# Linear attention in a decoder kernel: key and value bias as a TensorE product, with ScalarE reading the bank

### What is the reference?

```python
def _fm(t):
    return jax.nn.elu(t) + 1.0            # = min(exp(t), 1) + relu(t)
# x = layernorm(stream), 32 sequences of 64 tokens, 16 heads of 8
q = _fm((x @ wq + bq).reshape(B, N, H, Dh))
k = _fm((x @ wk + bk).reshape(B, N, H, Dh))
v = (x @ wv + bv).reshape(B, N, H, Dh)
kv = jnp.einsum('bnhd,bnhe->bhde', k, v)
z = 1.0 / (jnp.einsum('bnhd,bhd->bnh', q, k.sum(axis=1)) + 1e-06)
out = jnp.einsum('bnhd,bhde,bnh->bnhe', q, kv, z).reshape(B, N, D) @ wo + bo
x = x + out
```

### What was edited?

TensorE adds the bias to the bank itself: after the product of the tile with the weights it accumulates a second product, a row of ones [1, 128] by the bias row [1, 256], into the same 256 columns. VectorE's bias step is gone. ScalarE takes exp and relu of the keys from bank 2 and, as a fifth step, copies the values from bank 2 to `kvb`. The projection of a tile now waits until ScalarE has made all four parts of the tile before it and copied its values. Before it waited for the query parts and for VectorE's bias step.

```diff
@@ buffers @@
-        den = twice("den", [P, H0], at=w1)
+        den, ones_row = twice("den", [P, H0], at=w1), sb("ones_row", [1, P], at=w1)
@@ def pool_first @@
             filled.on(POOL.memset(neghalf[:], -0.5))
+            filled.on(POOL.memset(ones_row[:], 1.0))
@@ def lin_project @@
             if n > 0:
-                PE.wait_ge(parts_made, 4 * n - 2)
+                PE.wait_ge(parts_made, 4 * n)
                 PE.wait_ge(biased, n)
             PE.matmul(bank[1][:, 0:P], wq0[:], hT[u][:], start=True, stop=True).then_inc(q_made, 1)
-            PE.matmul(bank[2][:, 0:2 * D], hT[u][:], wkv0[:], start=True, stop=True).then_inc(kv_made, 1)
+            PE.matmul(bank[2][:, 0:2 * D], hT[u][:], wkv0[:], start=True, stop=False)
+            PE.matmul(bank[2][:, 0:2 * D], ones_row[:], bkv0[0:1, :], start=False, stop=True).then_inc(kv_made, 1)
@@ VectorE @@
-        def lin_bias(n):
-            u = n % 2
-            DVE.wait_ge(kv_made, n + 1)
-            if n == 0:
-                DVE.wait_ge(first_ld.sem, first_ld.n)
-            if n > 1:
-                DVE.wait_ge(parts_made, 4 * (n - 1))
-                DVE.wait_ge(sums_made, 2 * n - 2)
-            DVE.tensor_tensor(kvb[u][:, 0:2 * D], bank[2][:, 0:2 * D], bkv0[:], ALU.add).then_inc(biased, 1)
@@ def vector_linear @@
-                run(lin_bias, m - 2)
@@ def lin_exps @@
-            ACTE.wait_ge(biased, n + 1)
-            ACTE.activation(k_exps[u][:], kvb[u][:, 0:D], ACT.Exp).then_inc(parts_made, 1)
-            ACTE.activation(k_pos[u][:], kvb[u][:, 0:D], ACT.Relu).then_inc(parts_made, 1)
+            ACTE.wait_ge(kv_made, n + 1)
+            ACTE.activation(k_exps[u][:], bank[2][:, 0:D], ACT.Exp).then_inc(parts_made, 1)
+            ACTE.activation(k_pos[u][:], bank[2][:, 0:D], ACT.Relu).then_inc(parts_made, 1)
+            if n > 1:
+                ACTE.wait_ge(sums_made, 2 * n - 2)
+            ACTE.activation(kvb[u][:, D:2 * D], bank[2][:, D:2 * D], ACT.Copy).then_inc(biased, 1)
```

More of the change, by code:

```diff
@@ L333, in norm_move @@
             ACTE.activation(dst.bitcast(F32R) if z.rounds else dst, z.turn, ACT.Copy).then_inc(z.moved, 1)
-        zeroed = 3
+        zeroed = 4
         x_cuts = (0, 2, 6, T)
```

### What does the profiler show before the change?

The page is one execution under the profiler, slowest core; times in us unless marked ns, Lnnn a source line. Parts: engine busy times, 40 slices in busy tenths (PEclk is TensorE's granted clock), DMA queues, the critical chain, the costliest instruction groups (busy, mean ns, idle before and its releaser), DMA issues.

```text
span 723.3 us, 20275 instructions
## 1 busy us (share of the span) xinstructions
PE 626.2 (87%) x6543; PEld 493.3 (68%) x6543; DVE 450.8 (62%) x1687; ACT 340.0 (47%) x814; POOL 285.3 (39%) x512
## 2 busy tenths in 40 slices
PE   5996999998469999996789999899977899999980
PEld 3665877777259999985568878687855566666660
DVE  5987899999324444433655667655756566665665
ACT  3644666656236666653445544352332244444440
POOL 3414655564422222213522122430715555555551
PEclk9999999999869999996999999999999899999995
DMA  8491000000099999917930000000112233333325
GB/s 208 89 326 34 22 22 18 18 19 16 1 176 135 162 160 140 154 24 204 372 126 1 2 1 3 16 16 1 48 38 62 64 80 86 81 83 85 80 73 182
DMA packets 86166, 61.96 MB, mean 86 GB/s; under 512 B 21056, under 2 KB 75968, under 8 KB 85936
## 3 DMA queue, kind: packets, MB, share of 16 engines
q1 hardware_dynamic: 81584, 54.01, 37.9%
q0 software_dynamic: 2528, 5.20, 2.0%
q10 hardware_dynamic: 1952, 1.45, 0.7%
HBM read 37.42 MB, written 23.22 MB: 84 GB/s over the span
## 4 chain that ended last, share of the span: by engine, by line
PE 51%; DVE 17%; issue 17%; POOL 8%; ACT 3%; DMA 3%; DVEq 1%; POOLq 0%; ACTq 0%; SPq 0%
PE banks L954 6%; PE banks L1846 5%; PE banks L1864 5%; PE banks L1847 5%; PE banks L946 3%; PE banks L1856 3%; POOL routed_rows L1768 3%; DVE top L756 2%; DVE pr L758 2%; PE banks L1313 2%; DVE tot L768 2%; POOL rstd L314 2%; DVE h L321 2%; PE banks L937 2%; PE banks L939 2%
## 5 line engine op out<-in xcount | busy, mean ns | idle before, releaser
L314 POOL TENSOR_TENSOR rstd<-ve,neghalf 128x1 f32<-128x1 f32 x80 | 44.9, 562 | 172.0 <-DVE ve L308 172.0
L1993 POOL DMA_INDIRECT answers<-yn,answer_at x47 | 49.2, 1047 | 65.9 <-DVE yn L1957 64.4
L1864 PEld LDWEIGHTS banks<-narrow_mem,ghid 128*128 128x128 f32 x376 | 50.3, 196 | 30.9 <-issue 30.8
L1106 DVE TENSOR_TENSOR YT<-YT,banks 128x64 f32 x104 | 23.0, 221 | 70.2 <-PE banks L962 62.7
L1313 PE MATMUL banks<-wpo,ghid 128*128 128x128 f32 x512 | 64.8, 280 | 0.0
L1931 DVE TENSOR_TENSOR ghid<-ghid,banks 128x512 f32<-128x512 f32 x47 | 32.3, 687 | 50.8 <-PE banks L1847 50.8
L1140 POOL CAST zx<-HT 128x128 fp32r x104 | 28.4, 297 | 86.5 <-PE banks L939 78.1
L1690 ACT ACTIVATE ghid<-banks 128x512 f32<-128x512 f32 x64 | 38.3, 598 | 50.8 <-PE banks L1302 47.6
L1313 PEld LDWEIGHTS banks<-wpo,ghid 128*128 128x128 f32 x512 | 60.5, 193 | 2.0 <-issue 0.5
L1864 PE MATMUL banks<-narrow_mem,ghid 128*128 x376 | 51.4, 281 | 8.5 <-DVE yn L1949 7.7
L321 DVE TENSOR_SCALAR h<-X,mv,rstd 128x128 f32<-128x128 f32 x80 | 41.7, 533 | 24.4 <-POOL rstd L314 23.5
(11 more groups left out here) (279 smaller groups left out, 1620.3 us busy)
## 6 DMA issues: line engine op xcount, KB each, us to landing
routed_rows<-pad_row SPq DMA_DIRECT2D x1, 16576.5 KB, 116.1
w<-in_L_ffn_W SPq DMA_DIRECT2D x2, 4096.0 KB, 27.0
gb<-in_gamma_beta SPq DMA_DIRECT2D x47, 128.0 KB, 3.2
xg<-routed_rows SPq DMA_DIRECT2D x47, 64.5 KB
narrow_mem<-in_L_ffn_Wa SPq DMA_DIRECT2D x1, 2048.0 KB, 12.1
wpi<-in_proj_inT SPq DMA_DIRECT2D x1, 1024.0 KB, 18.3
ctxT<-in_ctxT SPq DMA_DIRECT2D x32, 32.0 KB, 2.2
ctxd<-in_ctx SPq DMA_DIRECT2D x32, 32.0 KB, 2.2
```

Source lines behind the costliest of these rows:

```text
L314: POOL.tensor_tensor(z.rstd[n % 2][:], z.ve[n % 2][:], neghalf[:, 0:1], ALU.pow).then_inc(z.root, 1)
L1864: m = PE.matmul(bank[5][:, 0:D], prodT[n % 2][:, c, :], narrow_mem[:, bass.ds(e + c * D, D)], start=(c == 0), stop=(c == C1 - 1))
L1993: POOL.indirect_dma_start(a["answers"], bass.IndirectOffsetOnAxis(ap=answer_at[n % ANSWERS][:, 0:1], axis=0), yn[n % ANSWERS][:], None).th ...
```

### What were the times without the change?

| | before |
|---|---|
| median of 3 runs | 728.74 us (726.47 to 729.27) |
| profiled execution, its own time | 724.64 us |
| its span | 723.3 us |
| busy over the span | PE 87%, DVE 62%, ACT 47%, POOL 39% |
| 24 to 30 us, of 6.00 us | PE busy 5.63, PE weight loads 3.81, DVE 6.00, ACT 4.05, POOL 2.64 |
| 36 to 42 us, of 6.00 us | PE busy 5.63, PE weight loads 3.81, DVE 6.00, ACT 3.98, POOL 2.90 |
| granted TensorE clock in both stretches | 1.00 |
| one product of 256 columns for keys and values (L412) | 2 records, 415 ns each, overlapping |
| one bias instruction of VectorE (L471) | 418 ns, 16 of them |
| one copy of 128 columns by ScalarE from a bank (L333) | 272 ns |

### Faster or slower?

Run time went up by 4.8%.

| | before | changed |
|---|---|---|
| median of 4 runs | 728.10 us | 761.22 us (756.44 to 764.77) |
| profiled execution, its own time | 724.64 us | 756.44 us |
| its span | 723.3 us | 755.1 us |
| first projection (tile 0) | 8.34 us | 8.51 us |
| projection of tile 9 | 30.05 us | 50.42 us |

The ratio is 1.0485, with a 95% interval of 1.0437 to 1.0534: slower by nearly 5%, three times the predicted loss. Of the 31.8 us between the two spans, 28.8 us are there when the cross attention begins.

A forecast was written before the change was run, and what follows sets the result against it. The prediction took a longer loop through TensorE and ScalarE to pace the linear attention: 11 x 0.84 = 9.2 us, plus about 0.8 at both ends, all reaching the end: 728.7 + 10 = 738.7 us, within 733.5 to 743.

The forecast's parts named there:

- a longer loop: Linear attention, iterations 7 to 17: next projection waits for ScalarE's last copy; 3.22 us against 2.38, 9.2 us in all.
- The unloading of VectorE: Linear attention: without its 0.41 us bias instruction VectorE could run at about 2.0 us a tile, but the loop sets the pace.
- the rival that VectorE keeps the pace: Linear attention: TensorE and ScalarE hide their new work; 11 tiles less 0.33 us, 725 us; faster by over 0.5%: 0.03.
- The step that failed: TensorE in the linear attention: bias product has as many columns as the key and value projection, so costs 0.43 us.
- the fill: Start of the linear attention, before the loop holds: paced by the normalisation, should hardly move.

The follow-up runs named there:

- the loop opened: Changed kernel, but ScalarE makes the key and query parts and value copy ahead of its move of the output transpose: 751.94 us, ratio 1.0382.

### Why was the prediction wrong?

**What it said.** It forecast 738.7 us (733.5 to 743), a loss of 10 us; the kernel took 761.22. It argued that the change moves the pace of the linear attention from VectorE to a longer loop: projection, output transpose, ScalarE's move, its four parts and the new copy of the values, next projection. It put the loop at 3.22 us a tile against 2.38. It held that TensorE pays 0.43 us for the bias product, as for the projection of the same 256 columns. And it left all of TensorE's other products at their old cost.

**The direction was right, and the loop exists.** With ScalarE's part alone (no bias product, so no bias of keys and values) the pace was 2.70 us a tile and the kernel took 730.63 us, ratio 1.0072 (1.0036 to 1.0108). In the changed kernel the loop set the pace only for the last tiles, once TensorE ran at full rate; there it had the forecast members and took 3.52 us, and ScalarE's share of it was 1.72 us against 1.81 forecast: the last three of its five steps came 0.15 and 0.16 us apart instead of 0.25, and from the start of the value copy to the next projection it was 0.42 us, not 0.33. The unloading of VectorE brought no gain, as forecast. (In the rival that VectorE keeps the pace, the forecast took 0.33 us a tile where its own 2.38 and 2.0 give 0.38; that moves the rival's 725 us by about half a microsecond.) But this loop is the smaller part of the loss, so the right direction says little for the sum.

**The step that failed: the product was priced by its columns alone.** It contracts over one row. The prediction treated that as if it had 128 rows, and this shape is the main cause of the loss: 18.6 of the 28.8 us lost by the start of the cross attention. With the same bias product contracted over 128 rows (1/128 times 128 equal rows), and nothing else changed, the kernel took 739.34 us, ratio 1.0188 (1.0111 to 1.0265), where the one-row product gives 1.0485 (1.0437 to 1.0534). By that ratio it would take some 742 us beside the 728.1 of before, inside the forecast range. By the start of the cross attention it had lost 10.2 us, where the forecast had 10, and a tile took 3.13 us where the forecast had 3.22. That the totals agree so closely is partly luck: 2.0 us of the 10.2 were lost in the fill, which the forecast put at nothing.

**What one row costs, first: two stops a tile.** The weight load of the one-row product and the one behind it each stand still for 0.33 us at full rate, 0.65 at half rate. With 128 rows they run on under the product in front. From projection to output transpose it is 1.80 us with one row and 1.42 with 128; a tile takes 3.52 against 3.13 us. The Trainium skill says in "TensorEngine Tiling (Array Packing)", Key Properties, that a change of tiling mode drains TensorE. The stops fit that, with 0.33 us at each change to and from one row and none with 128 rows, but no trace names the mode.

**Second, and more: TensorE's low rate lasts through most of the stage.** In the changed kernel the unchanged projection of 256 columns took 0.85 us up to 51.7 us and 0.43 behind it; before the change it was fast from about 14 us. The prediction held that the fill, the first five tiles, would hardly move, as the normalisation paces it. With TensorE at half rate it did move: the projection of the sixth tile began 8.7 us later than before (28.91 against 20.25). At the low rate TensorE alone needed 5.24 us a tile, so it was busy 8.00 of 8.00 us and neither ScalarE's loop nor VectorE mattered. With the one-row product alone, ScalarE and VectorE working in the old order, the rise came at 40.9 us in the profiled run and the kernel took 754.71 us (runs of 747.09 to 763.43) against 724.83. With the loop opened and the one-row product kept, it took 751.94 us, ratio 1.0382 (1.0319 to 1.0445). So the low rate follows the product and not the loop. The Trainium skill says in "TensorE: Matmul & The Clock Gate", Part 1, that TensorE starts at 1.2 GHz and that activity lifts it to 2.4. The traces agree that it starts there. They also show that TensorE can be shown as wholly busy, 8.00 of 8.00 us from 20 to 28 us, with the one-row product in each tile, and stay there up to 51.7 us.

**The sum, by the start of the cross attention.** In one profile of each kernel it began at 57.0 us before, at 61.4 with ScalarE's part alone, at 67.3 with the product of 128 rows as well, and at 85.8 with the product of one row: 4.4 us for the loop, 5.8 for the product as such, 18.6 for its single row. Another 3.0 us were lost behind that point, where the first two groups of 16 query products took 3.68 and 3.80 us instead of 2.06. Part of that comes without the one-row product: with ScalarE's part alone the first group took 3.43 us, and 1.5 us were lost there. Of the 18.6, the stops are 4 to 6 by estimate (0.39 us a tile, for the ten tiles behind the fill or for all 16), and the rest, 12 to 15, is put down to the low rate. No run measured that split by itself.

**Why the profile misled.** In the linear attention of the changed kernel the granted clock reads 1.00 at half rate and at full rate alike. That holds only ahead of the first fall that a trace shows. Later in the same trace, from 94 to 102 us, it reads 0.50 where a group of query products takes 3.80 us instead of 2.06. With three more products on TensorE before the first tokens, the rate rises early and falls again, and the clock reads 0.50 from 14 to 28 us. So up to its first fall the level could be read only from what a known product takes. The kernel before had this too, up to about 14 us: the two records of its projection of 256 columns span 1.06 us at 11.53 and 0.60 at 15.94. The prediction read the steady stretch from 24 us on and never asked whether the change would put off the rise.

**What stays open.** Whether the stops or the few busy rows hold the rate down. With 64 rows the stops were the same, the rise came at about 30 us and the kernel took 744.21 us, ratio 1.0194 (1.0157 to 1.0232): the ratio can't be told from that of 128 rows, but the cross attention began at 78.4 us, between the 67.3 of 128 rows and the 85.8 of one. So the rows seem to count for something, but the stops aren't cleared. A change of the row count doesn't always hold the rate down: the kernel before has products over 64 rows in each tile, with a stop of 0.65 us before those at 12.52 us, and its rate rose at about 14. The moment of the rise also differs among kernels that share the one-row product (51.7, 40.9, 34.5 and, with the three extra products, 33.4 us in four profiles, three of them of the kernel's shortest run), so a single profile's moment is weak evidence; the times carry the verdict.

### What carries over to other kernels?

Price a small product on TensorE by its rows as well as its columns: here one that changed the row count between full products stopped the weight loads on both sides, and with it in each tile the whole engine stayed at its low rate, which cost more than the product. Where a bias is already broadcast over the partitions, contracting over all 128 rows with weights of 1/128 costs no more columns, and saved some 60% of the loss here (ratio 1.0188 instead of 1.0485), though the kernel stayed slower than the one before. When a change touches the first microseconds of TensorE's work, compare the time of one unchanged product before and after, at several moments, and don't rely on a granted clock of 1.00 ahead of the first fall that the trace shows.

### What did the runs show of the hardware?

- Ahead of the first fall in a trace the granted clock reads 1.00 at either level: in the changed kernel the same 256-column product took 0.85 us at 29.75 and 0.43 us at 54.8. Behind that fall it followed the products: 0.50 from 94 to 102 us, at half rate.
- TensorE can stay at the low level without being idle, in the changed kernel: 8.00 of 8.00 us shown as busy, in the stretch from 20 to 28 us, at the low rate.
- The high level can be lost within microseconds in the fill: in the changed kernel with three more products of 512 columns ahead of it, the level was high by 7.1 us; behind a wait of 0.94 us and two tiles with the one-row product it was gone at about 13, and came back at about 33.4.
- A product of 64 rows stops the weight loads like one of a single row: 0.65 us at half rate, 0.33 at full.
